# One head per unit of row maxima, with up to 1024 keys, in place of two heads with up to 512

### What does this kernel compute?

```python
x = x + _layernorm(attn_ref(_layernorm(x), ...))       # layer 1, causal
#   q, k, v = split(x @ W_qkv + b_qkv); q, k rotated by position
#   attn = softmax(q @ k.T / sqrt(8) + causal); out = (attn @ v) @ W_proj + b_proj
x = x + _layernorm(ffn_ref(_layernorm(x), ...))        # layer 2
#   h = _layernorm(x) * g + b; the same attention without a mask and a rotation; x = x + o @ wo + bo
#   hn2 = _layernorm(x) * g + b; one of 8 experts per token: relu(hn2 @ w1 + b1) @ w2 + b2
```

### What does the change do?

A unit of the maxima is one head, on half `r` of the rows, with all keys of its 128 queries, up to 1024, in place of two heads, one on each half, with up to 512 keys. Units alternate between the halves (`r` = 1, then 0), and two that follow each other are placed in the same step. The matmuls of a unit still write at most 512 columns each. The minimum over two partial results (`joins`) is gone, and `NM` has one plane for each half of the queries. The turn of the first half stands after unit `lower + 7`, before it stood after `lower + 3`.

```diff
@@ -73,9 +73,8 @@
 
 def max_units(causal):
 
-    return [(pp, qt, c, min(HALF, (P * (qt + 1) if causal else T) - c)) for half in range(2) for pp in range(2)
-            for qt in range(half * NT // 2, (half + 1) * NT // 2)
-            for c in range(0, P * (qt + 1) if causal else T, HALF)]
+    return [(r, pp, qt, P * (qt + 1) if causal else T) for half in range(2)
+            for qt in range(half * NT // 2, (half + 1) * NT // 2) for pp in range(2) for r in (1, 0)]
 
 
 UNITS = {layer: max_units(layer == 1) for layer in (1, 2)}
@@ -130,12 +129,12 @@
 
     units = UNITS[layer_of(i)]
     items = []
-    lower = sum(qt < NT // 2 for _, qt, _, _ in units)
+    lower = len(units) // 2
     for u in range(len(units)):
         items.append(("max", i, g, u))
         if u in (lower - 1, len(units) - 1):
             items.append(("split", i, g, int(u >= lower), items[-1]))
-        if u == lower + 3:
+        if u == lower + 7:
             items.append(("turn", i, g, 0))
     return items
 
@@ -166,15 +165,15 @@
             todo = [side.get(g * len(steps) + s, []) for s in range(len(steps))]
             nxt = (i, g + 1) if g < G - 1 else (i + 1, 0)
             if nxt[0] < N_IT:
-                cost = np.cumsum([0.0] + [2 * keys + 75 for _, _, _, keys in UNITS[layer_of(nxt[0])]])
+                cost = np.cumsum([0.0] + [keys + 75 for _, _, _, keys in UNITS[layer_of(nxt[0])]])
                 busy = np.array([sum(vector_cost(x, layer_of(x[1])) for x in items) for items in todo])
                 room = np.diff(pace, prepend=0) / pace[-1] * (cost[-1] + busy.sum() * 0.75) - busy * 0.75
                 pace_g = np.cumsum(np.maximum(room, 1))
                 s = 0
                 for it in max_items(*nxt):
-                    if it[0] == "max":
+                    if it[0] == "max" and it[3] % 2 == 0:
                         u = it[3]
-                        s = int(np.searchsorted(pace_g / pace_g[-1], (cost[u] + cost[u + 1]) / 2 / cost[-1]))
+                        s = int(np.searchsorted(pace_g / pace_g[-1], (cost[u] + cost[u + 2]) / 2 / cost[-1]))
                     todo[s] = todo[s] + [it]
                 for s, items in enumerate(todo):
                     todo[s] = [it for it in items if it[0] != "norm"] + [it for it in items if it[0] == "norm"]
@@ -269,7 +268,7 @@
         av_done = isem("av_done")
         mask_done = isem("mask_done")
         o_evacuated = isem("o_evacuated")
-        max_split, joined = isem("max_split"), isem("joined")
+        max_split = isem("max_split")
         rows_in = [isem(f"rows_in{n}") for n in range(2)]
         xin_in, res_in, xn_out, res_out = isem("xin_in"), isem("res_in"), isem("xn_out"), isem("res_out")
         stats_done, rstd_done, norm_done = isem("stats_done"), isem("rstd_done"), isem("norm_done")
@@ -313,7 +312,7 @@
         MASKS = sb("MASKS", [P, 2, 2, P], BF16, att)
         KRB = sb("KRB", [NPART, T], BF16, att)
         KRR = sb("KRR", [NPART, T], F32R, att)
-        NM = sb("NM", [P, 2, 2, 16], F32, att)
+        NM = sb("NM", [P, 2, 16], F32, att)
         NMP = sb("NMP", [P, 2, 2, NPART, 8], F32, att)
         NMT = sb("NMT", [NPART * 16, 2, P], F32, att)
         slots = [att.enter_context(nc.psum_tensor(f"slot{n}", [P, T], F32)) for n in range(2)]
@@ -379,10 +378,6 @@
         slot_use = {it: n for n, it in enumerate(order)}
         norms = {it[1:]: n for n, it in enumerate(it for it in flat if it[0] == "stats")}
         masked = {it[2]: n for n, it in enumerate(it for it in flat if it[0] == "mask")}
-        joins = {}
-        for it in flat:
-            if it[0] == "split" and UNITS[layer_of(it[1])][it[4][3]][2]:
-                joins[it] = len(joins)
         per_group = {i: len(STEPS[layer_of(i)]) for i in range(N_IT)}
         steps_before = {(i, g): sum(per_group[x] * G for x in range(i)) + per_group[i] * g
                         for i in range(N_IT) for g in range(G)}
@@ -544,7 +539,7 @@
                 def do_max(it):
                     _, i, g, u = it
                     causal = layer_of(i) == 1
-                    pp, qt, c, keys = UNITS[layer_of(i)][u]
+                    r, pp, qt, keys = UNITS[layer_of(i)][u]
                     if u == 0:
                         if i + g == 0:
                             pe.wait_ge(s_late, 16 * len(late_loads))
@@ -552,20 +547,17 @@
 
                         pe.wait_ge(stack_in[g], STACK_IN * (i + 1))
                     wait_slot_free(pe, it)
-                    at = qt * P - c
-                    masked = causal and 0 <= at < keys
-                    for s in range(2):
-                        lo = RG * s
-                        last = nc.tensor.matmul(slot(it)[:, HALF * s:HALF * s + keys],
-                                                QALL[lo:lo + MROW, g, qt // 4, pp, qt % 4 * P:(qt % 4 + 1) * P],
-                                                KALL[lo:lo + MROW, g, pp, c:c + keys], start=True, stop=not masked)
-                    if masked:
-                        for n in range(2):
-                            for s in range(2):
-                                lo, skip = RG * s, RG * n
-                                last = nc.tensor.matmul(slot(it)[:, HALF * s + at + skip:HALF * s + at + P],
-                                                        IDB2[lo:lo + RG, n], MASKS[lo:lo + RG, 0, n, skip:],
-                                                        start=False, stop=n == 1)
+                    lo = RG * r
+                    for c in range(0, keys, HALF):
+                        e = min(c + HALF, keys)
+                        masked = causal and e == keys
+                        last = nc.tensor.matmul(slot(it)[:, c:e], QALL[lo:lo + MROW, g, qt // 4, pp, qt % 4 * P:(qt % 4 + 1) * P],
+                                                KALL[lo:lo + MROW, g, pp, c:e], start=True, stop=not masked)
+                        if masked:
+                            for n in range(2):
+                                skip = RG * n
+                                last = nc.tensor.matmul(slot(it)[:, e - P + skip:e], IDB2[lo:lo + RG, n],
+                                                        MASKS[lo:lo + RG, 0, n, skip:], start=False, stop=n == 1)
                     last.then_inc(slot_full[slot_use[it] % 2], 1)
 
                 def do_turn(it):
@@ -774,23 +766,15 @@
                     layer = layer_of(i)
                     if kind == "max":
                         _, _, g, u = it
-                        pp, qt, c, keys = UNITS[layer][u]
+                        r, pp, qt, keys = UNITS[layer][u]
                         half, s = qt // 4, stage_of(i, g)
-                        if qt % 4 == 0 and pp == 0 and c == 0 and s:
+                        if u % (len(UNITS[layer]) // 2) == 0 and s:
 
                             dve.wait_ge(max_split, 2 * (s - 1) + half + 1)
                         wait_slot_full(dve, it)
-                        at = pp * 4 + qt % 4
-                        emptied(nc.vector.tensor_reduce(NM[:, half, c // HALF, at::8],
-                                                        slot(it)[:].rearrange("p (s k) -> p s k", s=2)[:, :, 0:keys],
-                                                        AX.X, ALU.max, negate=True), it)
-                    elif kind == "split":
-                        half, last = it[3], it[4]
-                        if it in joins:
-
-                            wait_slot_emptied(dve, last)
-                            nc.vector.tensor_tensor(NM[:, half, 0], NM[:, half, 0], NM[:, half, 1], ALU.min)\
-                                .then_inc(joined, 1)
+                        at = r * 8 + pp * 4 + qt % 4
+                        emptied(nc.vector.tensor_reduce(NM[:, half, at:at + 1], slot(it)[:, 0:keys], AX.X, ALU.max,
+                                                        negate=True), it)
                     elif kind == "rec":
                         dve.wait_ge(den_in, 16 * (i + 1))
                         nc.vector.reciprocal(DEN[:], DEN[:]).then_inc(rec_done, 1)
@@ -907,15 +891,12 @@
                     layer = layer_of(i)
                     if kind == "split":
                         _, _, g, half, last = it
-                        if it in joins:
-                            pool.wait_ge(joined, joins[it] + 1)
-                        else:
-                            wait_slot_emptied(pool, last)
+                        wait_slot_emptied(pool, last)
                         s = stage_of(i, g)
                         if s:
 
                             wait_slot_full(pool, ("turn", *divmod(s - 1, G), half))
-                        nm = NM[:, half, 0].rearrange("p (s b) -> p s b", s=2)
+                        nm = NM[:, half].rearrange("p (s b) -> p s b", s=2)
                         link(rounded(NMP[:, half, :, 0, :].bitcast(F32R), nm))
                         nc.gpsimd.tensor_tensor(NMP[:, half, :, 1, :].bitcast(F32R), nm, NMP[:, half, :, 0, :],
```

### What did one profiled run look like?

One profiled execution on the slowest core, in us unless ns is written; L12 is line 12 of the kernel. 1 busy time (PEld: TensorE's weight loads), 2 busy tenths in 40 slices (PEclk: granted clock), 3 DMA queues, 4 the chain that ended last, 5 costly groups with the idle time before them and its releaser, 6 DMA issues. The chain is left out here.

```text
span 1691.2 us, 25756 instructions
## 1 busy us (share of the span) xinstructions
PE 1365.6 (81%) x9453; PEld 638.6 (38%) x9453; DVE 1164.7 (69%) x1750; ACT 975.0 (58%) x2016; POOL 520.0 (31%) x696
## 2 busy tenths in 40 slices
PE   2389979888987988889998899988999999720775
PEld 1144444444443443333333333333333333220675
DVE  4467766875776577868897788867888887030575
ACT  0045665664565564567776677756777777600443
POOL 2224233424445251422004130222300030017587
PEclk9579999998998998899999999999999999955898
DMA  2231221312232231223132221012212000039331
GB/s 78 85 91 64 78 75 55 115 58 72 92 101 66 67 99 51 77 86 140 35 132 90 77 89 39 29 50 88 78 39 66 28 26 16 28 109 352 101 99 49
DMA packets 66121, 133.96 MB, mean 79 GB/s; under 512 B 7643, under 2 KB 42878, under 8 KB 61616
## 3 DMA queue, kind: packets, MB, share of 16 engines
q1 hardware_dynamic: 62672, 123.95, 23.7%
q0 software_dynamic: 3328, 8.41, 1.4%
HBM read 80.28 MB, written 59.28 MB: 83 GB/s over the span
## 5 line engine op out<-in xcount | busy, mean ns | idle before, releaser
L784 DVE TENSOR_REDUCE NM<-slot 128x2 f32<-128x1024 f32 (+2 forms) x896 | 953.5, 1106 | 277.4 <-PE slot L559 174.6
L751 ACT ACTIVATE PT<-stb 128x512 f32<-128x512 f32 x1664 | 863.7, 582 | 435.9 <-PE stb L661 434.0
L661 PE MATMUL stb<-QALL,KALL 64*128 64x512 f32 (+3 forms) x1792 | 587.8, 429 | 9.9 <-ACT PT L751 8.8
L559 PE MATMUL slot<-KALL,QALL 62*128 62x512 f32 (+3 forms) x1792 | 469.9, 461 | 119.5 <-DVE NM L784 88.1
L634 PE MATMUL OB<-PT,VG 128*32 128x512 f32 (+3 forms) x3584 | 447.7, 579 | 14.6 <-POOL PT L942 13.9
L661 PEld LDWEIGHTS stb<-QALL,KALL 64*128 64x128 f32 x1792 | 281.9, 191 | 305.6 <-ACT PT L751 238.1
L559 PEld LDWEIGHTS slot<-KALL,QALL 62*128 62x128 f32 x1792 | 209.8, 192 | 345.4 <-DVE NM L784 223.3
L903 POOL TENSOR_SCALAR NMP<-NM 128x16 fp32r<-128x16 f32 x64 | 13.1, 205 | 523.0 <-DVE NM L792 362.5
L942 POOL TENSOR_SCALAR_AFFINE_SELECT PT<-PT 128x512 f32<-128x512 f32 x128 | 79.7, 638 | 221.7 <-ACT PT L751 221.7
L634 PEld LDWEIGHTS OB<-PT,VG 128*32 128x32 f32 x3584 | 75.1, 110 | 142.6 <-issue 115.6
L566 PE MATMUL slot<-MASKS,IDB 64*128 64x128 bf16 (+1 forms) x1024 | 88.2, 218 | 0.0
(11 more groups left out here) (113 smaller groups left out, 936.5 us busy)
## 6 DMA issues: line engine op xcount, KB each, us to landing
KALL<-k_scratch SPq DMA_DIRECT2D x64, 256.0 KB
QALL<-q_scratch SPq DMA_DIRECT2D x128, 128.0 KB
heads_scratch<-OT SPq DMA_DIRECT2D x32, 512.0 KB, 2.8
q_scratch<-parts SPq DMA_DIRECT2D x32, 256.0 KB
sorted_scratch<-in_no_token SPq DMA_DIRECT2D x8, 962.5 KB
XS<-sorted_scratch SPq DMA_DIRECT2D x40, 192.5 KB, 2.4
k_scratch<-parts SPq DMA_DIRECT2D x14, 512.0 KB
NUM<-heads_scratch SPq DMA_DIRECT2D x8, 512.0 KB, 5.1
```

Source lines behind the costliest of these rows:

```text
L559: last = nc.tensor.matmul(slot(it)[:, HALF * s:HALF * s + keys], QALL[lo:lo + MROW, g, qt // 4, pp, qt % 4 * P:(qt % 4 + 1) * P], KALL[lo: ...
L661: last = nc.tensor.matmul(o[:, col:col + HALF - off], KALL[lo:lo + KROWS, g, pp, kt * P:(kt + 1) * P], QALL[lo:lo + KROWS, g, half, pp, of ...
L751: nc.scalar.activation(PT[:, n % 2, j, 0:width_of(pieces)], stb[:, m % 3, 0:width_of(pieces)], ACT.Exp, scale=SCALE).then_inc(exp_done[n % ...
L784: emptied(nc.vector.tensor_reduce(NM[:, half, c // HALF, at::8], slot(it)[:].rearrange("p (s k) -> p s k", s=2)[:, :, 0:keys], AX.X, ALU.m ...
```

### What were the times without the change?

| | before |
|---|---|
| median of 3 runs | 1694.66 us (1691.27 to 1697.32) |
| profiled execution, its own time | 1692.89 us |
| its span | 1691.2 us |
| mean granted clock of TensorE | 0.923 |
| TensorE, matmuls busy | 1365.6 us (81%) |
| VectorE busy | 1164.7 us (69%) |
| ScalarE busy | 975.0 us (58%) |
| GpSimd busy | 520.0 us (31%) |

### Did it help?

Slower: a run takes 10.4% more time than it did.

| | before | after |
|---|---|---|
| median | 1695.99 us (1691.27 to 1697.98, 4 runs) | 1871.57 us (1862.26 to 1880.41, 4 runs) |
| ratio | | 1.1039, 95% interval 1.0974 to 1.1104 |
| profiled execution, its own time / its span | 1692.89 / 1691.2 us | 1880.41 / 1878.6 us |
| mean granted clock of TensorE | 0.923 | 0.847 |
| TensorE / VectorE busy | 1365.6 / 1164.7 us | 1588.9 / 1172.7 us |

What follows compares the result with a forecast made beforehand. It took TensorE's own order as the path, with TensorE and VectorE holding each other up. Later fills 23 us, plus added reductions 5, minus joins 10, gave +18 us: 1713 us, range 1686 to 1742.

Steps and rivals of the forecast that it cites:

- the delay of the long units: Units with over 512 keys, both streams now on one half: each fills about 0.24 us later, 23 us on the path.
- TensorE's own order is then the path: Where the change acts, slots are often filled late: 175 of 206 us of VectorE's idle time ended with a filling matmul.
- The minima over two partial results go, a gain of 10 us: 48 joins leave VectorE's work, which removes 10.2 us.
- 128 more reductions of 151 ns, a quarter of them on the path, 5 us: Causal layer, 32 reductions per group for 24: 19 us added on VectorE, a quarter counted, 5 us.
- stand in longer bursts that two slots cannot hide: Causal layer's short reductions, 128 to 512 keys, come in longer bursts; no size of its own given.
- the 184 us: All 768 units with over 512 keys filling about 0.24 us later; most hides, one eighth, 23 us, on the path.

### Why the prediction had the side right and the size wrong

The prediction said slower, 1713 us, at most 1742; measured were 1872 us. The side was right, but not for the reason that made the size: the delay of the long units, its main term, comes to some 27 to 45 us of the 176 as measured (below). The main cause of the measured outcome is TensorE's granted clock, which fell from a mean of 0.92 to 0.77 over the causal layer: that layer took 154 us more (617.1 to 771.4 us). Length times clock went from 568 to 594 us, so that by this count about 26 us are more work or waiting and about 128 us are the clock. In layer 2 the same count gives 8 us and 25 us of the 33 us (788.0 us at 0.98 to 820.7 us at 0.95). The clocks are known to two digits, which is 4 us either way, and the count takes all time to scale with TensorE's clock; it is a bookkeeping, and no run held the clock fixed. What supports it: TensorE did not wait more in the causal layer (66 us idle, 81 us before), while the time in which it was busy, with the same matmuls, rose from 536 to 705 us.

Two parts of the change bring the clock down, each shown by a run of its own:

- One head per unit for the short rows of the causal layer (128 to 512 keys), which makes 16 units of 8. Put alone into the kernel before, this cost 88 us (1783.8 us), nearly all in clock: the causal layer went to 0.81. Taken out of the changed kernel it gave 81 us back (1790.3 us), and a causal group without side work went from 41.9 us at a clock of 0.71 to 30.9 us at 1.00.
- Both streams of a unit on one half of the rows. Put alone into the kernel before, this cost 110 us (1806.0 us): 69 in the causal layer, 35 in layer 2. By length times clock some 29 of the 69 us and 18 of the 35 us are more work or waiting, the rest the clock. The order of the units that came with it cost nothing (1696.4 us).

Point by point:

- "TensorE's own order is then the path": borne out. TensorE was busy for 223 us more in a kernel that took 187 us more, VectorE for only 8 us more.
- The minima over two partial results go, a gain of 10 us: they went, but what that gave cannot be told. With them and with both streams of a unit on one half, layer 2 took 823.2 us; without them it took 809.1 to 821.5 us in four kernels that have the units of the change there, a spread wider than the gain.
- 128 more reductions of 151 ns, a quarter of them on the path, 5 us: the price of one was right (153 ns by the lengths after), and this is the first step that failed. The prediction saw that the short units "stand in longer bursts that two slots cannot hide" and gave that no price. Measured, the short units alone cost 88 us, of which their 19 us of VectorE can be only a part; length times clock puts nearly all of it on the clock.
- Each of the 768 long units fills 0.24 us later, one eighth of it on the path, 23 us: of the right order, on the low side. A group of layer 2 without side work took 0.5 us more at full clock, 9 us in 16 groups. With the shared half and only 8 short units, a causal group without side work took 1.1 to 2.2 us more at full clock, 18 to 36 us in 16 groups. Together that is 27 to 45 us at full clock, an estimate from three groups. So most of the 184 us was hidden, as forecast; in layer 2 an attention matmul starts together with a unit, and the three streams take 0.72 us.
- The range stretched the same terms and had none for the clock. The steps were all priced at full speed, though the causal layer of the kernel before already stood at 0.92, with stretches at 0.83 (380 to 420 us and 520 to 580 us). This is the failed step behind the other: two attention matmuls of 384 columns took 0.77 us with the clock at 0.50 and 0.47 us at 1.00, and TensorE was busy for 87% of that layer.

That two halves of the rows work at once agrees with the Trainium skill, TensorEngine Tiling (Array Packing), Key Properties: different tiles of the array can load weights and multiply in parallel. Here a pair of 512 columns on two halves took 0.50 us, and two on one half 0.72 us, with an attention matmul of the other half beside them.

The trace of the changed kernel shows the clock swing in a causal group without side work: granted clock 1.00 until short units stand alone behind the attention's last matmuls, with waits of 0.37 and 0.32 us for a reduction between them, then 0.50, which is 1.2 GHz of 2.4, for some 24 us. The Trainium skill, TensorE: Matmul & The Clock Gate, A second HAM failure mode: psum-queue depth-cycling, tells of a kernel with bf16 matmuls of 512 columns that cycles through banks of PSUM, in which short and frequent idle times between groups of matmuls made the clock swing between its two levels. The trace agrees in the swing and in where it starts, but it does not show that such idle times are enough: the kernel before has waits of 0.42 and 0.34 us near the start of a group, and one of 2.13 us behind them, and keeps its clock.

What stays open: which property of the short units lets the clock fall. With one head per unit they are twice as many, each streams on one half alone, and TensorE waits for VectorE between them; these were not tried apart. One half alone is not enough: with 8 short units, each of two heads on one half, the burst at the same place had no wait, was over in 0.9 us, and the clock stayed at 1.00. Waits alone are not enough by the kernel before. The run that issued two units together had the overlap of the halves back in the causal layer and added waits for slots, and its clock stayed low in that layer, at 0.76. So the lost overlap is not the whole of it, but none of this shows the waits as the cause.

### What carries over to other kernels?

On a TensorE-bound kernel look at the granted clock of the stretch first, and price a change that cuts TensorE's work into shorter or less overlapping pieces by what the stretch would cost at the lower level too, not only by the nanoseconds added. Cutting a slot's unit into shorter ones can cost more through the clock than through its overhead: here 19 us of added VectorE work went with 88 us of loss. Keep small matmuls on two halves of the rows next to each other, where the data allow it. Placing short units among long matmuls rather than in a burst of their own is worth a try; no run here tested that by itself.

### What did the runs show of the hardware?

- The clock stood at 0.50 while TensorE was marked busy for 96% of the time (20.2 of 21 us). A high busy share is no sign of a high clock, and a low one none of a low clock: from 238 to 241 us of the kernel before TensorE was busy for 1.62 of 3 us at a clock of 1.00.
- Within causal groups without side work the clock fell during a burst of short units of about 3 us and came back 14 to 24 us later, so the burst slowed far more work than its own.
- A reduction over one row of 1024 elements in PSUM took 1219 ns, one over two rows of 512 took 1220 ns.
